# Bands ahead of keys, transfers by head halves, step rows by ScalarE, and a new step order in a fused two-layer kernel

### Which function is being tuned?

```python
# layer 0: attention with clipped relative positions, 16 heads of 16
logits = einsum('bhqd,bhkd->bhqk', q, k) + einsum('bhqd,qkd->bhqk', q, rel_k)   # rel_k = table[clip(k - q, -16, 16) + 16]
w = softmax(logits)
x = x + (einsum('bhqk,bhkd->bhqd', w, v) + einsum('bhqk,qkd->bhqd', w, rel_v)) @ Wo.T + bo
# one expert of four per token, then a layer norm
h = gelu(einsum('th,ehi->tei', x_n, W1) + b1)
x = x + layer_norm(einsum('te,tei->ti', onehot(argmax(x_n @ W_router)), h) @ Wo_ffn + bo_ffn + x_n)
# layer 1: causal attention without relative positions, then a product in quantised numbers
x = x + softmax(q1 @ k1.T / 4, causal) @ v1 @ Wout.T + b_out
y = round(x / (max|x| + 1e-8) * 127) @ ternary(weight).T * (w_scale * (max|x| + 1e-8) / 127)
x = x + y
```

### What was edited?

- The four products of the band (two tiles by two head halves) go to four banks and run ahead of all key products. ScalarE copies each out of PSUM by itself.
- The band is written to `e_scr` from SyncE's queue (before: ScalarE's), for tile 0 one head half at a time. The windows of tile 0 are read back by head half too, half of them issued by SyncE and half by ScalarE. Pass 0 waits for the low half at pair 0 and for the high half at pair 4.
- `rel` is zeroed in four parts, one of them by VectorE and one before GpSimd's first deviation.
- `k0` is no longer zeroed and then filled from a sum with the step rows: ScalarE writes step rows times a 0/1 column into the whole of `k0`, then VectorE and ScalarE put the 16 key rows of each head over it, with the bias added. TensorE's products with the step rows are dropped.
- The softmax weights leave for `w_scr` and come back as `band` by head half, the low half after four pairs.
- In the last stage GpSimd also raises the variance to the power +0.5 (scaled by the square of 1e-8/127), which replaces two of VectorE's small operations of `quantise` by one; `bit` is parted into `bit_T` and `bit`.
- ORDER_TABLE and ON_SCALAR are new (19 pairs on ScalarE before, 20 after).

```diff
-ON_SCALAR = (0, 3, 4, 9, 10, 12, 15, 16, 17, 18, 21, 22, 23, 24, 25, 28, 29, 30, 31)
+ON_SCALAR = (1, 4, 6, 9, 10, 11, 12, 13, 14, 15, 16, 17, 18, 19, 21, 23, 26, 29, 30, 31)
...
-    keys1 0
     scores 0, values0 0
-    scores 1
+    scores 1, keys1 0
     scores 2
-    scores 3, probs_T 0
-    scores 4, probs_T 1
-    scores 5
+    scores 3
+    scores 4
+    scores 5, probs_T 0, probs_T 1
     scores 6
-    scores 7, probs_T 2, probs_T 3
-    scores 8, sums 0
-    scores 9, values1 0
-    scores 10, inverse 0, sums 1, probs_T 4
-    scores 11, probs_T 5
-    scores 12, weigh 0, unload 0, probs_T 6, probs_T 7
-    scores 13, inverse 1, probs_T 8, weigh 1, probs_T 9, band_T 0, unload 1, b1 0
-    scores 14
-    scores 15, sums 2, rel_v 0, probs_T 10, probs_T 11, out0 0, ffn_stats 0, weigh 2, inverse 2
-    probs_T 12, ffn_in 0, sums 3, unload 2, probs_T 13, router 0, probs_T 14, probs_T 15, experts 0
-    weigh 3, inverse 3, unload 3, up 0, up 1, band_T 1, up 2, gelu 0, rel_v 1
...
+    scores 7, probs_T 2, values1 0, probs_T 3, sums 0, sums 1
+    scores 8
+    scores 9, inverse 0
+    scores 10, probs_T 4
+    scores 11
+    scores 12
+    scores 13, probs_T 5, probs_T 6
+    scores 14, weigh 0, unload 0, probs_T 7, inverse 1, probs_T 8, b1 0, unload 1, weigh 1
+    probs_T 9, probs_T 10, band_T 0
+    scores 15, rel_v 0, sums 2, probs_T 11, out0 0, weigh 2, ffn_stats 0, inverse 2, probs_T 12
+    ffn_in 0, probs_T 13, sums 3, router 0, probs_T 14, unload 2, probs_T 15, experts 0, weigh 3
+    inverse 3, unload 3, up 0, band_T 1, up 1, rel_v 1, up 2, up 3, out0 1
...
-    scores 31, out1 0, inverse 6, probs_T 28, unload 6, weigh 6, probs_T 29, probs_T 30, probs_T 31
-    sums 7, x3_stats 0, inverse 7, weigh 7, unload 7, quantise 0, out1 1, x3_stats 1, bit 0
-    quantise 1, bit 1, finish 0, finish 1
...
+    scores 31, out1 0, inverse 6, probs_T 28, weigh 6, probs_T 29, probs_T 30, probs_T 31, unload 6
+    sums 7, weigh 7, x3_stats 0, inverse 7, unload 7, quantise 0, out1 1, x3_stats 1, bit_T 0
+    bit 0, quantise 1, bit_T 1, finish 0, finish 1, bit 1
...
+        BAND_BANK = ((5, 6), (1, 2))
...
+            for half in range(C):
+                sp.wait_ge(band_copied, half + 1)
+                sp.wait_ge(tail_made, half + 1)
+                sp.dma_start(skewed(e_scr[0], half=half, halves=1), band[:, 0, half, :, :].rearrange("p j h -> p (j h)")).then_inc(band_written[half], 16)
+            sp.wait_ge(band_copied, 2 * C)
+            sp.wait_ge(tail_made, 2 * C)
+            sp.dma_start(skewed(e_scr[1]), band[:, 1, :, :, :].rearrange("p o j h -> p o (j h)")).then_inc(band_written[2], 16)
+            sp.wait_ge(scr_zeroed[0], 16)
+            for half in range(C):
+                sp.wait_ge(zeros_made, half + 1)
+                sp.wait_ge(band_written[half], 16)
+                for g, queries, keys in windows(0, 0):
+                    if g < RG // 2:
+                        sp.dma_start(rel0[queries, half, keys, :].rearrange("p k h -> p (k h)"), window(e_scr[0], g, half, 1)).then_inc(rel_loaded[half], 16)
+            sp.wait_ge(zeros_made, 3)
+            sp.wait_ge(rel1_zeroed, 1)
+            sp.wait_ge(scr_zeroed[1], 16)
+            sp.wait_ge(band_written[2], 16)
+            for g, queries, keys in windows(1, 0):
+                sp.dma_start(rel1[queries, :, keys, :].rearrange("p o k h -> p o (k h)"), window(e_scr[1], g)).then_inc(rel_loaded[2], 16)
...
-                if step == "unload" and u < 2 * T and u % 2 == 1:
-
-                    t = u // 2
-                    sp.wait_ge(exped, PAIRS * (t + 1))
+                if step == "sums" and u < 2 * T:
+
+                    t, half = u // 2, u % 2
+                    sp.wait_ge(exped, RG * (u + 1))
+                    if half == 0:
+                        sp.wait_ge(band_written[2 if t else 0], 16)
+                        if t == 0:
+                            sp.wait_ge(band_written[1], 16)
                     for g, queries, keys in windows(t, MARGIN - key0[t]):
-                        sp.dma_start(window(w_scr[t], g), probs0[t][queries, :, keys, :].rearrange("p o k h -> p o (k h)")).then_inc(w_written[t], 16)
-                    sp.wait_ge(w_written[t], 16 * RG)
-                    sp.dma_start(band[:, t, :, :, :].rearrange("p o j h -> p o (j h)"), skewed(w_scr[t])).then_inc(band_loaded[t], 16)
+                        sp.dma_start(window(w_scr[t], g, half, 1), probs0[t][queries, half, keys, :].rearrange("p k h -> p (k h)")).then_inc(w_written[u], 16)
+                    sp.wait_ge(w_written[u], 16 * RG)
+                    sp.dma_start(band[:, t, half, :, :].rearrange("p j h -> p (j h)"), skewed(w_scr[t], half=half, halves=1)).then_inc(band_loaded[u], 16)
...
+            Gp.memset(plus_half[:, :], 0.5).then_inc(ones_made, 1)
             Gp.memset(wk0_mem, 0.0).then_inc(wk0_zeroed, 1)
-            Gp.memset(k0[:, 2:RG, :, :], 0.0).then_inc(k0_zeroed[1], 1)
             Gp.memset(w0[:, :, S:, :], 0.0).then_inc(w0_zeroed, 1)
-            pool.wait_ge(ones_made, 2)
+            Gp.memset(rel0[:, 0, :, :], 0.0).then_inc(zeros_made, 1)
+            pool.wait_ge(const_loaded, 16)
+            Gp.tensor_copy(step_mem[:, :].rearrange("p (m i) -> p m i", i=R), step_blocks.unsqueeze(2).broadcast_to([P, BLOCKS + 1, R])).then_inc(steps_spread, 1)
+            pool.wait_ge(ones_made, 3)
             for u in range(T):
                 deviation(u)
             pool.wait_ge(xn_ready, T)
+            Gp.memset(rel0[:, 1, :, :], 0.0).then_inc(zeros_made, 1)
+            Gp.memset(rel1[:, 0, :, :], 0.0).then_inc(zeros_made, 1)
             pool.wait_ge(pack_loaded["k"], 16)
             pool.wait_ge(wk0_zeroed, 1)
             Gp.tensor_copy(wk0_mem.rearrange("p (n d) -> p n d", d=ROWS)[:, :, 0:DK], wk0_plain[:, :, :].rearrange("p c (h d) -> p (c h) d", d=DK)).then_inc(wk0_padded, 1)
-            pool.wait_ge(const_loaded, 16)
-            Gp.tensor_copy(step_mem[:, :].rearrange("p (m i) -> p m i", i=R), step_blocks.unsqueeze(2).broadcast_to([P, BLOCKS + 1, R])).then_inc(steps_spread, 1)
-            Gp.memset(rel0[:, :, :, :], 0.0).then_inc(zeros_made, 1)
-            Gp.memset(rel1[:, :, :, :], 0.0).then_inc(zeros_made, 1)
...
+                    if step == "x3_stats":
+                        pool.wait_ge(wide_var_ready, t + 1)
+                        Gp.tensor_tensor(std[:, t:t + 1], std[:, t:t + 1], plus_half[:, :], ALU.pow).then_inc(std_ready, 1)
...
+            def spread_steps(half, groups):
+
+                for r in groups:
+                    A.activation(k0[:, r, 2 * half:2 * half + 2, :], step_k.unsqueeze(1).broadcast_to([P, 2, S]), ACT.Copy, scale=row_group[:, r:r + 1]).then_inc(steps_in_keys, 1)
+            act.wait_ge(const_loaded, 16)
+            act.wait_ge(steps_spread, 1)
+            spread_steps(0, range(RG))
             for u in range(T):
                 act.wait_ge(xT_psum, u + 1)
                 copy(XT[:, :, of_tile(u)], chunks(bank(XT_BANK[u])[:, 0:C * P])).then_inc(xT_sbuf, 1)
+            spread_steps(1, range(2))
             act.wait_ge(pack_loaded["q"], 16)
             for u in range(T):
                 act.wait_ge(q_psum, C * u + 1)
                 A.activation(q_plain[:, 0, of_tile(u)], bank(Q_BANK[u][0])[:, 0:P], ACT.Identity, bias=setup("bq")[:, 0:1]).then_inc(q_sbuf, 1)
             for t in range(T):
-                if t == 1:
-                    act.wait_ge(steps_spread, 1)
-                    for g in range(2):
-                        ins = A.activation(step_bk[:, g, :], step_k, ACT.Identity, bias=setup("bk")[:, g:g + 1])
-                    ins.then_inc(step_bk_made, 1)
-                act.wait_ge(qr_psum, t + 1)
-                copy(band[:, t, :, 0:BAND, :], bank(5 + t).rearrange("p (o r h) -> p o r h", o=C, h=H8)[:, :, 0:BAND, :]).then_inc(band_copied, 1)
-                act.wait_ge(band_copied, t + 1)
-                act.wait_ge(tail_made, t + 1)
-                act.dma_start(skewed(e_scr[t]), band[:, t, :, :, :].rearrange("p o j h -> p o (j h)")).then_inc(band_written[t], 16)
-
-            for half in range(2):
-                act.wait_ge(k0_zeroed[half], 1)
+                for o in range(C):
+                    act.wait_ge(qr_psum, C * t + o + 1)
+                    copy(band[:, t, o, 0:BAND, :], bank(BAND_BANK[t][o])[:, 0:D].rearrange("p (r h) -> p r h", h=H8)[:, 0:BAND, :]).then_inc(band_copied, 1)
+            spread_steps(1, range(2, RG))
+            act.wait_ge(scr_zeroed[0], 16)
+            for half in range(C):
+                act.wait_ge(zeros_made, half + 1)
+                act.wait_ge(band_written[half], 16)
+                for g, queries, keys in windows(0, 0):
+                    if g >= RG // 2:
+                        act.dma_start(rel0[queries, half, keys, :].rearrange("p k h -> p (k h)"), window(e_scr[0], g, half, 1)).then_inc(rel_loaded[half], 16)
+
+            act.wait_ge(steps_in_keys, 2 * RG)
             act.wait_ge(k0_psum, 2)
```

(122 more changed lines are left out.)

26 lines of the change are left out of this document (12 added, 14 removed).

### What does the profiler show before the change?

One profiled execution on the slowest core, in us unless ns is written; L12 is line 12 of the kernel. 1 busy time (PEld: TensorE's weight loads), 2 busy tenths in 40 slices (PEclk: granted clock), 3 DMA queues, 4 the chain that ended last, 5 costly groups with the idle time before them and its releaser, 6 DMA issues.

```text
span 140.9 us, 2851 instructions; the slowest of 8 cores (134.8 to 140.9 us)
## 1 busy us (share of the span) xinstructions
PE 125.3 (89%) x1000; PEld 110.0 (78%) x1000; DVE 81.7 (58%) x327; ACT 60.7 (43%) x181; POOL 43.2 (31%) x61
## 2 busy tenths in 40 slices
PE   7987999999995699799999999999999899998621
PEld 7866888898674588679999999999998669885300
DVE  6742916999994266781014354400338698778982
ACT  3134166999995145210610110020029777799000
POOL 8409999993403720142103200300000212000110
PEclk9999999999999689999999999999999999999975
DMA  4898271979934199913394000000000000000002
GB/s 112 164 332 253 62 233 55 154 188 323 331 138 115 17 224 293 357 48 112 50 287 191 0 5 0 0 0 5 0 0 0 0 0 5 2 2 0 5 0 74
DMA packets 7370, 14.57 MB, mean 103 GB/s; under 512 B 1628, under 2 KB 3932, under 8 KB 7356
## 3 DMA queue, kind: packets, MB, share of 16 engines
q0 software_dynamic: 1840, 6.95, 17.8%
q1 hardware_dynamic: 4828, 6.52, 17.1%
q10 hardware_dynamic: 688, 0.92, 1.8%
HBM read 11.24 MB, written 2.87 MB: 100 GB/s over the span
## 4 chain that ended last, share of the span: by engine, by line
PE 48%; DMA 14%; ACT 11%; DVE 10%; issue 8%; POOL 4%; SPq 3%; DVEq 0%; ACTq 0%
PE PS L854 28%; PE PS L932 7%; ACT w L577 6%; PE PS L1047 5%; DMA w_scr<-w 5%; DMA rel<-e_scr 4%; ACT rel L577 3%; PE PS L962 3%; POOL rel L453 3%; DMA band<-w_scr 3%; DMA FN<-in_pack_k 3%; DVE sm L702 2%; PE PS L999 2%; ACT wt L536 1%; PE PS L982 1%
## 5 line engine op out<-in xcount | busy, mean ns | idle before, releaser
L577 ACT ACTIVATE rel<-sm,mx 128x256 f32<-128x256 f32 (+1 forms) x48 | 24.7, 548 | 6.5 <-DVE mx L702 5.5
L438 POOL TENSOR_TENSOR rs<-rs,minus_half 128x1 f32<-128x1 f32 x10 | 5.9, 595 | 64.0 <-DVE rs L630 63.9
L702 DVE CUSTOM_DVE_ANT_0 sm<-PS,rel 128x256 f32<-128x256 f32 x32 | 18.0, 614 | 3.1 <-issue 3.1
L932 PE MATMUL PS<-k,q 128*128 128x256 f32 x64 | 16.5, 398 | 0.0
L854 PE MATMUL PS<-w,w_mem 128*128 128x128 f32 x128 | 15.8, 278 | 0.0
L854 PE MATMUL PS<-rel,w_mem 128*128 128x128 f32 x128 | 15.6, 278 | 0.0
L854 PEld LDWEIGHTS PS<-rel,w_mem 128*128 128x128 f32 x128 | 14.9, 192 | 0.3
L854 PEld LDWEIGHTS PS<-w,w_mem 128*128 128x128 f32 x128 | 14.9, 192 | 0.2
L608 ACT ACTIVATE w<-PS 128x512 f32<-128x512 f32 x4 | 2.4, 597 | 28.4 <-PE PS L854 28.4
L932 PEld LDWEIGHTS PS<-k,q 128*128 128x128 f32 x64 | 12.4, 204 | 1.6
L962 PE MATMUL PS<-const_mem,rel 128*128 128x128 f32 x80 | 12.0, 280 | 1.4 <-ACT wt L536 1.3
(11 more groups left out here) (164 smaller groups left out, 221.1 us busy)
## 6 DMA issues: line engine op xcount, KB each, us to landing
w_mem<-in_w POOLq DMA_DIRECT2D x8, 512.0 KB, 8.9
rel<-e_scr SPq DMA_DIRECT2D x8, 158.0 KB, 3.2
wf_mem<-in_wf POOLq DMA_DIRECT2D x1, 1024.0 KB, 9.6
e_scr<-band ACTq DMA_DIRECT2D x2, 384.0 KB, 4.3
band<-w_scr SPq DMA_DIRECT2D x2, 384.0 KB, 3.6
late_mem<-in_late POOLq DMA_DIRECT2D x1, 768.0 KB, 10.5
w_scr<-w SPq DMA_DIRECT2D x4, 158.0 KB, 5.0
w_scr<-rel SPq DMA_DIRECT2D x4, 158.0 KB, 5.4
```

Of the source, the lines that this page charges most:

```text
L438: Gp.tensor_tensor(rs[:, n:n + 1], rs[:, n:n + 1], minus_half[:, :], ALU.pow).then_inc(rs_ready, 1)
L577: ins = A.activation(dst, sm[:, n % S_RING, i, 0:nk], ACT.Exp, bias=mx[:, a, h:h + 1], scale=-1.0, accum_out=sums[:, a, h:h + 1])
L702: ins = V.tensor_tensor_reduce(out=sm[:, n % S_RING, i, 0:nk], in0=bank(n % S_RING)[:, i * S:i * S + nk], in1=added, scale=1.0, scalar=3.0 ...
L932: ins = TE.matmul(bank(n % S_RING)[:, i * S:i * S + nk], q, k, start=True, stop=True)
```

### How fast was the old version?

| | before |
|---|---|
| median of 3 runs | 140.1 us (139.53 to 140.36) |
| profiled execution: span of its slowest core | 140.9 us |
| spans of its cores | 134.8 to 140.9 us |
| TensorE busy | 125.3 us (89%) |
| VectorE busy | 81.7 us (58%) |
| ScalarE busy | 60.7 us (43%) |
| GpSimd busy | 43.2 us (31%) |

### Did it help?

Run time went up by 2.8%.

| | before | after |
|---|---|---|
| median of the timed runs | 140.0 us (139.5 to 140.4, 4 runs) | 144.5 us (143.0 to 145.7, 4 runs) |
| ratio to before | | 1.028 (1.021 to 1.035) |
| profiled execution: spans of its cores | 134.8 to 140.9 us | 138.1 to 141.5 us |
| first expert product, core 2 | 57.2 us | 60.5 us |
| from there to the end of the span, core 2 | 77.9 us | 77.6 us |

The ratio leaves out executions in which one die ran slower, and the median of after does not; its two undisturbed executions took 143.0 and 143.4 us. A time is 1.9 us longer than the longest span of its own execution (143.43 against 141.5 us). By that, the profiled execution of before, with a span of 140.9 us, would be a time of 142.8 us, longer than any of its four timed runs, and its slowest core, from which the rows of before were read, is a late one.

The account below looks back on a forecast made before the run. TensorE's full expert stage was taken as the bound, so only an earlier first expert product counts: 3.3 us from the first scores plus 1.5 us of idle, 4.8 us in all, giving 135.3 us, 8 times in 10 between 132.5 and 138.8.

Parts of the forecast that it names:

- Whatever brings the first expert product forward brings the end forward one for one: Expert stage: TensorE is busy 40.00 of 40 us from 65 to 105 us, so an earlier start moves the end nearly equally.
- The first scores win 3 to 3.5 us: Before the experts: the band's low half lands at about 19 us instead of 22.3, winning 3 to 3.5 us; counted as 3.3.
- The trip of the weights gets 2 to 3 us shorter by halves: Before `band_T 0`: low half leaves four pairs earlier, last trip carries half the bytes, saving 2 to 3 us; not counted itself.
- TensorE's idle time, 1.5 us of it, comes back: Wait at `band_T 0`, 45 to 50 us: of TensorE's 2.2 us idle, 1.5 us is won, the rest lost to small stalls.
- The new order is worth 0.2 us either way, in the last stage: Last stage: one small VectorE operation per tile dropped, another added; with the new order there, 0.2 us either way.
- The way to a slower kernel: Start: band writes queue behind SyncE's weight loads, ScalarE holds high-half keys, layer 1 stalls: about 142 us; slower by over 0.5%: 0.06.

### Why was the prediction wrong?

It forecast 135.3 us; the kernel took 144.5 us against 140.0, a ratio of 1.028. The main cause has two parts. The first is the new step table with its list of ScalarE's copies. It puts the value product of layer 1 and both sums of pass 0 ahead of the first scores of the second pass, and the turn between the passes takes 3.4 to 4.3 us on the eight cores instead of 1.7. Of the 3.3 us by which the first expert product comes later on core 2, 2.3 are lost there. The second is ScalarE's new step rows ahead of its first copies. They leave TensorE idle early, after which its clock fell to 0.50 on three of eight cores, which span up to 141.5 us against 138.1 to 138.3 on the cores that stayed at full clock; and the metric is the slowest core. With the old table and list put back alone the kernel took 140.1 us, with the step rows moved alone 140.2 us, each 0.6% above before, and with both it took 140.7 us where before took 142.7, a ratio of 0.987 (0.974 to 1.000).

- *Whatever brings the first expert product forward brings the end forward one for one.* This held: on core 2, at full clock in both, that product came 3.3 us later (57.2 to 60.5 us) and the span grew by 3.0 us (135.1 to 138.1 us).
- *The first scores win 3 to 3.5 us.* The term was far too large, and what there was of it did not last. The sum took the landing of the band's windows, at about 19 us, as the limit, and on core 2 they had landed by 19.1 us, with the first add at 19.4. But it compared this with one late core of before (22.5 us); core 2 of before had 20.3 us, so that the gain there was 0.95 us. On the cores with the clock at 0.50 the first add came at 22.2 to 22.3 us. TensorE's first scores, forecast at 16.5 us, came at 18.2 us on core 2 and 21.0 us on core 7, since VectorE, from 14.6 us on (17.4 us on core 7), where TensorE had the key products ready, writes four parts of the keys (0.70 us each) and then the queries before they may start. And the third pair was 0.62 us behind again (24.57 against 23.95 us), since the key products of layer 1 had only been moved from ahead of the first scores to behind the second.
- *The trip of the weights gets 2 to 3 us shorter by halves.* On core 2 it went from 9.4 us (33.2 to 42.6) to 5.6 us for the last half (34.4 to 40.0). The mechanism was right, the size too small, and it was worth nothing: TensorE came to use the band at 47.2 us, 7.2 us after it had landed.
- *TensorE's idle time, 1.5 us of it, comes back.* The 2.2 us of idle between 45 and 50 us were those of the slowest core. Core 2 of before was busy for all 5 us there, so that such a core had nothing to win in that stretch.
- *The new order is worth 0.2 us either way, in the last stage.* This is the step that failed. The table was priced nowhere ahead of the experts. In the old kernel with only the new table and list the time between the first adds of pairs 7 and 8 grew from 1.7 to 4.0 us on core 2 and the kernel from 139.4 to 141.9 us. In the new kernel with the sums moved back behind the first scores of the second pass it was 2.9 us, so that the sums are about half of the growth.
- *What ScalarE gets to do at the start.* It had no term at all, and this failed as much. The table load of 1.28 us, hidden ahead of a wait before, and four activations of 2.56 us together stood ahead of the first copy, which came at 8.5 instead of 6.6 us.
- *The way to a slower kernel* named the new queue of the band writes and ScalarE's late keys, 142 us. Neither shows as a cause: on core 2 the windows landed by 19.1 us, it was VectorE's keys and queries that held the first scores, and the queue and the halves stayed in the kernel that came out at 0.987.

What stays open: of the 1.3% by which the kernel with both repairs beats before, little is seen on the cores at full clock (134.8 to 135.1 us on cores 1, 2 and 6 before, 134.2 to 136.0 us on seven cores with both), and its interval reaches 1.000. Before had cores whose first add came at 22.4 us and whose first expert product came at 62.5 us; the repaired one had seven cores within 0.7 us of each other. That the gain is this evenness fits the traces and was not tested by itself. Nor was it tried whether the table load alone, without the step rows, would be enough for the clock to fall, or whether the list of ScalarE's copies costs anything apart from the step table: the two were always changed together, but for one kernel with the new lines for pass 0 and the old list, in which TensorE waited 1.6 us for a copy of ScalarE's.

### What carries over to other kernels?

A transfer that comes back earlier is worth something only if the engine that waited for it arrives earlier too: after a change of a static order, look for the point where the scarce engine runs out of work, here ScalarE between two passes, and keep products that nobody waits for yet out of that gap. An earlier first item counts only if the third comes earlier too: work moved from ahead of it to behind it is not saved. Before putting work on an engine that seems idle at the start, ask whose first copy it will stand in front of. Take the reference point of a gain from several cores, since the slowest core's wait may be its own bad luck.

### What did the runs show of the hardware?

The same idle of 1.5 to 1.6 us of TensorE before its ninth microsecond left core 2 at full clock and core 7 at 0.50 for the next 5 us. Over the three kernels in which the products of q start at 9.0 us or later, 16 of 24 core traces show a clock under 1.00 from 10 to 15 us; over the kernels with a start by 8.1 us, before among them, it was 1 of 39, and the one core that started between (8.56 us) fell too. Within the 24 the length of the warm-up sorts them: the same 24 matmul instructions at the start took 4.3 to 4.6 us on seven cores, none of which fell, and 4.7 to 5.5 us on the other 17, of which 16 fell. Such a fall moved the first add by 2.9 us (19.4 to 22.3 us).

ScalarE's automatic table load ran ahead of the first activation's wait when that wait was for one semaphore (1.16 us on core 2 of before, 1.17 us with the step rows moved), and behind it in the kernel whose first activation has two waits ahead of it (4.74 us, as soon as the step rows' source was there). That the second wait is the reason is argued from these kernels, not shown.
